# Centring the feed-forward input with a product by (identity less 1/128)

**Profiler page.** How to read it: one execution, slowest core, us unless ns; L and a number is a source line. 1 busy time by engine, 2 the same in 40 slices (tenths; PEclk the granted TensorE clock), 3 DMA queues, 4 the chain that set the end, 5 groups by cost and what they waited for, 6 DMA issues and landing times.

```text
span 1758.8 us, 78319 instructions
## 1 busy us (share of the span) xinstructions
PE 1616.6 (92%) x30202; PEld 1140.1 (65%) x30202; DVE 1459.0 (83%) x3464; ACT 1359.4 (77%) x4742; POOL 1327.1 (75%) x1263
## 2 busy tenths in 40 slices
PE   5689999999999999899999999999999999989987
PEld 4566666666666666666666666666666666667664
DVE  8788887887988888878879788888798798888864
ACT  3387877877878878778788688787797887887872
POOL 2499878787788788787887787887878877868750
PEclk9799999999999999999999999999999999999999
DMA  4122222222222222222222222222222222222221
GB/s 117 26 70 56 64 62 53 60 75 63 58 64 60 53 69 68 64 53 59 63 53 73 66 63 52 57 63 72 66 57 63 54 50 68 56 57 56 51 47 34
DMA packets 205153, 106.19 MB, mean 60 GB/s; under 512 B 33910, under 2 KB 202356, under 8 KB 204788
## 3 DMA queue, kind: packets, MB, share of 16 engines
q1 hardware_dynamic: 202676, 100.14, 23.5%
q10 hardware_dynamic: 2112, 1.05, 0.2%
HBM read 18.38 MB, written 1.05 MB: 11 GB/s over the span
## 4 chain that ended last, share of the span: by engine, by line
PE 52%; DVE 14%; issue 13%; ACT 11%; POOL 6%; SPq 4%; DMA 1%; DVEq 0%; ACTq 0%; POOLq 0%
PE ps L1521 15%; PE ps L1533 7%; PE ps L1409 6%; PE ps L1458 6%; PE ps L1378 5%; PE ps L1573 3%; ACT exps L767 3%; POOL inv_norm L571 3%; PE ps L1445 3%; PE ps L1552 2%; DVE sin_part L1023 2%; POOL rotated L580 2%; PE ps L1369 2%; ACT L741 2%; ACT L740 2%
## 5 line engine op out<-in xcount | busy, mean ns | idle before, releaser
L571 POOL TENSOR_TENSOR inv_norm<-norm_floored,minus_half 128x16 f32<-128x16 f32 x192 | 557.1, 2902 | 274.9 <-DVE norm_floored L1041 267.1
L767 ACT ACTIVATE exps<-ps,neg_max 128x64 f32<-128x64 f32 x1536 | 465.5, 323 | 112.2 <-DVE neg_max L1000 105.3
L580 POOL TENSOR_TENSOR rotated<-rotated,inv_norm 128x512 f32<-128x512 f32 x384 | 401.1, 1045 | 0.1
L767 ACT ACTIVATION_READ_ACCUMULATOR exps<-ps,neg_max 128x1 f32 x1536 | 328.0, 214 | 0.0
L1521 PE MATMUL ps<-wqkv_high,shifted_low 128*128 128x512 f32 x576 | 309.2, 537 | 19.1 <-DVE rotated L1061 17.4
L1023 DVE TENSOR_TENSOR sin_part<-ps,rot 128x256 f32<-128x256 f32 x768 | 286.6, 415 | 5.7 <-ACT squares L799 5.0
L562 POOL TENSOR_TENSOR probs<-exps,inv_sum 128x256 f32<-128x256 f32 x384 | 236.0, 615 | 72.6 <-DVE inv_sum L1006 72.6
L1458 PEld LDWEIGHTS ps<-const,rotated 128*128 128x128 f32 x1536 | 191.0, 141 | 137.8 <-issue 90.8
L799 ACT ACTIVATE squares<-ps 128x512 f32<-128x512 f32 x384 | 239.2, 623 | 38.6 <-PE ps L1521 29.9
L1052 DVE TENSOR_TENSOR ps<-ps,rot 128x512 f32<-128x512 f32 x384 | 264.3, 688 | 0.0
L1061 DVE TENSOR_TENSOR rotated<-ps,sin_part 128x512 f32<-128x512 f32 x384 | 260.8, 679 | 0.4 <-issue 0.3
(11 more groups left out here) (180 smaller groups left out, 2753.1 us busy)
## 6 DMA issues: line engine op xcount, KB each, us to landing
v_moved<-v_tokens SPq DMA_DIRECT2D x768, 64.0 KB, 2.1
v_moved<-v_tokens SPq DMA_DIRECT2D x764, 32.0 KB, 1.9
wqkv_raw<-in_L_ffn_Wqkv_dram SPq DMA_DIRECT2D x48, 192.0 KB, 2.6
wo_sb<-in_L_ffn_Wo_dram SPq DMA_DIRECT2D x6, 512.0 KB
shifted<-stream SPq DMA_DIRECT2D x24, 128.0 KB, 2.3
shifted<-stream SPq DMA_DIRECT2D x24, 127.8 KB, 2.4
w_sb<-in_L_ffn_W_dram SPq DMA_DIRECT2D x6, 341.0 KB
x_tok<-in_x_dram ACTq DMA_DIRECT2D x4, 256.0 KB, 5.2
```

Of the source, the lines that this page charges most:

```text
L571: pool.tensor_tensor(inv_norm[:, n, :], norm2_floored[:, n, :], minus_half[:, :], ALU.pow).then_inc(inv_norm_ready, 1)
L580: pool.tensor_tensor(rotated[:, cs, :].rearrange("p (h d) -> p h d", h=8), rotated[:, cs, :].rearrange("p (h d) -> p h d", h=8), inv_norm[ ...
L767: last = act.activation(exps[:, s % 2, j, :], ps[:, scores_bank(s), j * KT:(j + 1) * KT], ACT.Exp, bias=neg_max[:, s % 2, j:j + 1], accum_ ...
```

**Starting point.**

| | us | share of the span |
|---|---|---|
| time of the profiled execution | 1760.59 | |
| its span | 1758.8 | |
| PE busy (TensorE matmul) | 1616.6 | 92% |
| DVE busy (VectorE) | 1459.0 | 83% |
| ACT busy (ScalarE) | 1359.4 | 77% |
| POOL busy (GpSimd) | 1327.1 | 75% |

**Reference program.**

```python
def ffn_layer(x, g, bln, W1, b1, W2, b2):
    mu = x.mean(-1, keepdims=True)
    var = ((x - mu) ** 2).mean(-1, keepdims=True)
    xn = (x - mu) / jnp.sqrt(var + 1e-05) * g + bln
    hg = xn @ W1 + b1
    a, gate = jnp.split(hg, 2, -1)
    return a * jax.nn.gelu(gate, approximate=False) @ W2 + b2
...
for i in range(DEPTH):
    x = attn_layer(shift_tokens(x), Wqkv[i], q_scale[i], k_scale[i], Wo[i]) + x
    x = ffn_layer(shift_tokens(x), ln_g[i], ln_b[i], W1[i], b1[i], W2[i], b2[i]) + x
```

**Patch.** GpSimd writes a second matrix, `centre_w` (identity less 1/128), once at the start. PE multiplies `ff_in` by it, which gives the centred input in PSUM. ScalarE copies it to `ff_in` and squares it from PSUM. VectorE's subtraction is gone, and its later reader of `ff_in` waits for ScalarE's copy.

```diff
+            pool.wait_ge(ident_in, 16)
+            pool.wait_ge(setup_pool, 1)
+            pool.tensor_tensor(centre_w[:, :], ident, mean_w[:, :], ALU.subtract).then_inc(centre_w_ready, 1)
...
             def square_centred(t):
 
-                act.wait_ge(centred, t + 1)
-                act.activation(ff_std[:, :], ff_in[:, :], ACT.Square).then_inc(ff_sq_ready, 1)
+                act.wait_ge(centred_ready, t + 1)
+                act.copy(ff_in[:, :], ps[:, PS_FF, :]).then_inc(centred_kept, 1)
+                act.activation(ff_std[:, :], ps[:, PS_FF, :], ACT.Square).then_inc(ff_sq_ready, 1)
...
-            def centre(t):
-
-                dve.wait_ge(mean_ready, t + 1)
-                dve.tensor_tensor(ff_in[:, :], ff_in[:, :], ff, ALU.subtract).then_inc(centred, 1)
-
...
                 dve.wait_ge(inv_std_ready, t + 1)
+                dve.wait_ge(centred_kept, t + 1)
                 dve.wait_ge(ff_w_in, FF_LOADS * (t // BATCHES + 1))
...
-                if t1 is not None and (u, s) == (3, 1):
-                    centre(t1)
...
                 if t1 is not None and (u, s) == (3, 1):
-                    mean(t1)
+                    centre(t1)
...
-            def mean(t):
+            def centre(t):
 
                 pe.wait_ge(ff_in_ready, t + 1)
-                nc.tensor.matmul(bank, mean_w[:, :], ff_in[:, :], start=True, stop=True).then_inc(mean_ready, 1)
+                pe.wait_ge(centre_w_ready, 1)
+                nc.tensor.matmul(bank, centre_w[:, :], ff_in[:, :], start=True, stop=True).then_inc(centred_ready, 1)
```

More of the change, by code:

```diff
@@ L126, in build @@
         mean_w = sb("mean_w", [P, P])
+        centre_w = sb("centre_w", [P, P])
         ln_eps = sb("ln_eps", [P, 1])
@@ L204, in build @@
         tail_pe, tail_dve = sem("tail_pe"), sem("tail_dve")
+        centre_w_ready = sem("centre_w_ready")
         last_product_ready, last_in_ready, last_mean_ready, last_centred, last_sq_ready, last_var_ready = (
@@ L229, in build @@
         o_kept = sem("o_kept")
[L230 to L233, removed]
+        wo_ready, var_ready, gate_ready, lin_ready, w2_ready = (
+            sem(n) for n in ("wo_ready", "var_ready", "gate_ready", "lin_ready", "w2_ready"))
+        ff_in_ready, centred_ready, centred_kept, ff_sq_ready, log_var_ready, std_seed_ready = (
+            sem(n) for n in ("ff_in_ready", "centred_ready", "centred_kept", "ff_sq_ready", "log_var_ready", "std_seed_ready"))
         var_seeded, var_reseeded, inv_std_ready, scaled_ready = (
```

**Outcome.** Change in run time: +0.54%.

The changed kernel took 1771.07 us (median of 4 runs, 1768.82 to 1773.47), the kernel before 1760.09 us (median of 4 runs, 1758.24 to 1767.63). The medians are 11.0 us apart. The ratio is 1.0054 with a 95% interval of 1.0029 to 1.0079, that is, slower by 9.5 us with an interval of about 5 to 14 us.

What follows compares the result with a forecast made beforehand. The prediction took ScalarE's gapless queue up to the seed, and VectorE's queue behind it, as the bound: 23 x 0.5 = 12 us at most, of which 8 us remain, giving 1769 us, range 1756 to 1777.

Steps and rivals of the forecast that it cites:

- VectorE's freed slot is worth nothing where VectorE waits for PE: Feed-forward turns: the subtraction's freed 0.60 us only lengthens VectorE's idle 0.79 us before PE's scores, so 0 gained.
- ScalarE has no gap, so the copy makes the seed late, and VectorE's queue with it: ScalarE runs gapless from square to seed; VectorE takes the seed at once, so both come about 0.5 us later.
- About 0.5 us a turn: ScalarE's added copy takes a slot of about 0.5 us in each of 23 turns: 12 us at most, 0.7%.
- Some is given back; 8 us of 12 remain: Over the 23 turns, part of the copy's delay is recovered, leaving 8 us of the 12 us.
- The first reason: Where VectorE was late for the input sum, its freed 0.60 us does count and gives some delay back.
- The second reason: The next wait for PE absorbs some of the delay from ScalarE's copy; no separate size given.
- The other side: VectorE, not PE, is behind at the scores in most turns: 23 x 0.6 = 14 us gained; faster by over 0.5%: 0.16.

**Why the prediction was right.**

The main cause of the measured 11 us: ScalarE's new copy stands in a stretch of ScalarE's queue that has no idle time up to the seed of the inverse deviation. VectorE, which took that seed 0.03 us after it was ready, straight behind its own rotary sum, now waits for it 22 times, 8.1 us in all (0.7 us before). A turn here is the work on one batch in one layer; 23 turns hold the changed layer norm. With the copy taken out (the scaled input is then left uncentred) the kernel took 1761.2 us against 1761.2 us before; with the copy kept, but moved one place earlier into 0.65 us of ScalarE's idle time, 1761.0 us. The kernel before with nothing but a spare copy added behind the square took 1774.0 us.

- *VectorE's freed slot is worth nothing where VectorE waits for PE.* Right in 18 of the 23 turns. The prediction read that VectorE stood idle 0.79 us for PE's scores just behind the subtraction, with PE busy up to them. The wait grew to 1.29 us, and with the subtraction gone and no copy put in its place the kernel was at 0.9992 (0.9977 to 1.0007) of the time before. With the subtraction kept and a spare copy put ahead of the square, VectorE's first refining step came 0.49 us later than before, against 0.42 us in the changed kernel, and the slots of copy and square on ScalarE account for that difference.
- *ScalarE has no gap, so the copy makes the seed late, and VectorE's queue with it.* Right in the 18 turns that don't come with a new layer, and shown by moving the copy alone. The Trainium skill, "PSUM — Partial Sum Buffer", section "Engine vs sequencer instructions", states that ScalarE's and VectorE's queues are strictly first in, first out; the trace agrees: the copies, exponentials and logarithm behind the new copy keep their order and move with it, and from the squares ahead of it to the start of the seed it is 4.34 us, against 3.91 us before (means over these 18 turns).
- *About 0.5 us a turn.* Slightly too large. The copy's slot is 0.47 us, and in 18 of 23 turns the layer norm's stretch, from VectorE's first instruction of it to its last, grew by 0.39 to 0.45 us. Three small terms stand beside the copy (means over these 18 turns). The square, which now reads PSUM, takes 0.03 us less (0.49 in place of 0.52). The exponentials start 0.03 us sooner behind the copy ahead of them (0.48 in place of 0.51), as before the change they started only when VectorE's maximum was there; in the turn at 852 us this slack was 0.08 us (858.66 to 859.21 before, 861.39 to 861.86 now). The logarithm's slot grew by 0.04 us. Together the way from the squares to the seed is 0.43 us longer.
- *Some is given back; 8 us of 12 remain.* The number was near: forecast 8 us, medians 11.0 us apart (interval 5 to 14), profiled spans 8.2 us apart. Two reasons were given for it, and the size, 4 us, was taken from no row; that it came this near is in part luck. The first reason, that the freed slot counts where VectorE was late for the input sum, held in fewer turns than 4 us would need, and by another way. VectorE is late in the five turns that come with a new layer: PE waits about 1.2 us for its input sum there. In two of them (they begin at 715.30 and 1544.40 us) VectorE had had no wait at the scores. With the change it waits 0.54 and 0.56 us there and starts the maximum no earlier (5.89 us after the layer norm's first instruction in both kernels in the one, 5.79 and 5.92 us in the other). But ScalarE had stood idle 0.30 us there for VectorE's subtraction, and that wait is gone: these turns grew by only 0.03 us. With the subtraction kept and a spare copy added, ahead of the square the first grew by 0.52 us and behind the square the second by 0.53 us; with the subtraction gone and no copy, the first shrank by 0.44 us. So the freed slot was worth nearly 0.5 us in such a turn, on ScalarE and not on VectorE.
- The second reason, that the next wait for PE absorbs the delay, isn't shown: the 22 stretches between the layer norms got 2.3 us longer in sum. With the spare copy behind the square they got 1.2 us shorter, with it ahead of the square 0.1 us, so nothing near 4 us is absorbed there.
- Two turns with a new layer got shorter by 0.86 and 0.88 us, and this goes with PE's granted clock. In the five turns of this kind VectorE's maximum starts either 5.79 to 5.94 us or 7.05 to 7.24 us after the layer norm's first instruction, in the kernel before, the changed one and all four variants. In every one of the late ones, and in none of the others, PE's granted clock had fallen to 0.5, the lower of its two levels (1.2 GHz), for about 3.5 us ahead of the maximum. In the turn that begins at 439.32 us it was 0.51 from 441.8 to 445.2 us in the kernel before, and 1.00 in the same stretch of the changed kernel (443.4 to 446.8 us). The profile of the kernel before has three such turns (439.32, 992.34 and 1268.88 us), that of the changed kernel one (996.16 us), and the two that lost the low clock are the two that got shorter. PE had stood idle 1.25 us for the input sum just before the clock fell, and 1.24 us in the turn where it did not fall; why it falls in one execution and not in another stays open. In the turn that had the low clock in both kernels (992.34 and 996.16 us) the growth was 0.03 us. So the three turns with a new layer whose clock was the same in both kernels lost 0.4 us less than the 18 others; five such turns would be 2 us of the 12 (an estimate from these three).
- The clock also moves whole runs. Of 23 runs of the kernel before, the three with the lowest mean granted clock (0.980 and 0.981) took 1766.4 to 1769.5 us, the four with the highest (0.990 and 0.991) 1755.9 to 1763.1 us. The 8.2 us of the profiles and the 11.0 us of the medians of four runs are not in conflict, and neither says more closely what the copy costs than 5 to 14 us.
- *The other side*, 1747 us if VectorE were the one behind at the scores: it wasn't. In 21 of 23 turns it already waited for the scores before the change, and in the other two its maximum came no earlier.
- What the prediction did not mention is PE's wait for the later square before the variance product: 7.4 us in all on the weight loads in the changed kernel. It did no harm: with a spare copy behind the square the ratio was 1.0072 with 0.9 us of this wait, with it ahead of the square 1.0074 with 10.1 us, and VectorE's refining step came 0.51 and 0.49 us later than before.

**What to carry to other kernels.**

An instruction taken off an engine gave nothing in most turns here, because the next wait on that engine was for somebody else: look at the first idle time behind the instruction and at what ends it. An instruction put on another engine cost nearly its slot where it stood between the last idle time and the next result that someone takes at once, and nothing where it stood ahead of that idle time and fitted into it; here one place in the order was worth about 10 us in 1770. Neither the engines' busy shares nor a long entry in the list of waits said this; the timeline of one turn did. It pays to read one turn of each kind, though: in turns with a new layer the freed slot did count and the change cost next to nothing.

**What the runs showed of the hardware.**

ScalarE's recorded durations stretch without its starts moving apart. In the turn at 717.96 us of the changed kernel the first exponential is recorded with 0.39 us and the next starts 0.30 us after it (724.65, 724.95); in the same turn before, 0.33 us and also 0.30 us (722.02, 722.32). So the slot is read from start to start. For a copy or square of 128x512 fp32 that reads PSUM it was 0.46 to 0.50 us where one followed the other without a gap, at recorded durations of 0.58 to 0.63 us. Where it read SBUF it was longer: 0.51 us for the spare copy of `ff_in` against 0.47 us for the changed kernel's copy from PSUM, and 0.52 us for the square of the kernel before against 0.49 us for that of the changed kernel (medians of 23). The Trainium skill, "ScalarE: Activation LUTs", section "What ACT_TABLE_LOAD costs", gives 186 ns + 0.833 ns an element for an activation with immediate scale and bias, and an overlap of about 93 ns between neighbours; an estimate from that page is 613 ns for one of 512 elements and 520 ns from start to start. The recorded 0.62 us of the square agrees, and so does its slot of 0.52 us where it reads SBUF; the slots of those that read PSUM are shorter, as measured above.

PE's granted clock fell to 0.5 for about 3.5 us in some of the turns with a new layer, and the scores came 1.3 us later there (VectorE's maximum at 7.05 to 7.24 us behind the layer norm's first instruction in place of 5.79 to 5.94 us). Which of these turns it hit differed from one profiled execution to the next: none of the six profiles has it in all five, and each has it in one to three.
